# Bounding the gathers in flight on GpSimd: each gather also waits for the landing of the one three before it

### What is the reference?

```python
h = jnp.maximum(_layernorm(x, axis=-1), 0.0)                 # x: (12500, 32)
# inside the layer, for src, dst: (412500,) and edge_attr: (412500, 32)
e_feat = jnp.concatenate([h[src], h[dst], edge_attr], axis=-1)   # (412500, 96)
hid = jax.nn.relu(e_feat @ W1 + b1)                          # W1: (96, 64)
v = hid @ W2 + b2                                            # W2: (64, 32)
x_cand = jax.ops.segment_max(v, dst, num_segments=num_nodes)
out = x + jnp.maximum(x_cand, h)
```

### What was edited?

Before each gather from the fourth on, GpSimd now waits until the gather three before it has landed, and then raises a semaphore, `paced`. The gathers no longer raise one semaphore for each of 16 chunk slots: four semaphores take them in turn, so TensorE, before it turns a chunk, waits on four semaphores (the last four gathers of the chunk, one on each) where it waited on one. The number of gathers and their order are unchanged.

```diff
--- before.py
+++ after.py
@@ -25,6 +25,8 @@
 PRE = 5
 GK = COLS - 1
 LEAD = 2
+LANES = 4
+NEAR = 3
 SA = 14
 SG = 7
 ROUND = 1.5 * 2 ** 23
@@ -185,7 +187,7 @@
         s_names = """const_ready root_ready blocks_ready w_in row_pad pads dst_in firsts_in x_win_in
             cent_done sq_done var_ready std_ready norm_step h_even_done h_stored
             base_step fall_done keep_staged end_staged half_ready end_turned end_kept loc_staged stage_pad zeros_ready term_stored
-            chunk_begun followed feat_turned feat_t_ready edge_hot_ready hid_sum hid_ready val_sum val_ready
+            chunk_begun followed paced feat_turned feat_t_ready edge_hot_ready hid_sum hid_ready val_sum val_ready
             best_half run_ready ends_turned ends_ready ends_split pick_ready best_done best_zero
             check_step worst_ready flag_turned flag_ready
             fin_turned fin_max fin_step out_ready out_done
@@ -193,7 +195,7 @@
             any_in any_gather_begun any_turned any_t_ready any_hid_sum any_hid_ready
             any_val_sum any_val_ready any_begun any_zero any_done any_all_done"""
         S = {n: sem(n) for n in s_names.split()}
-        s_gather = [sem(f"gathered{r}") for r in range(UNROLL)]
+        s_gather = [sem(f"gathered{r}") for r in range(LANES)]
         s_idx = [sem(f"idx_in{n}") for n in range(IDX // RING)]
         s_keep = [sem(f"keep_in{n}") for n in range(2)]
         s_key = [sem(f"key_in{n}") for n in range(2)]
@@ -220,7 +222,7 @@
         AUX = 16 * (2 + FOUR)
         NP, NG = -(-C // TWO), -(-C // FOUR)
         LOOPS = (NP - PRE) // UP
-        TURN = 16 * GK
+        TURN = 16 // LANES * GK
 
         def known(s):
             return isinstance(s, int)
@@ -496,10 +498,15 @@
                 for k in range(GK):
                     if c >= TWO * LEAD or not known(i):
                         follow(i, c // TWO - LEAD, c % TWO * GK + k)
+                    at = GK * c + k
+                    if at >= NEAR:
+                        pool.wait_ge(s_gather[(at - NEAR) % LANES],
+                                     i * (IDX * TURN) + 16 * ((at - NEAR) // LANES + 1))
+                        pool.sem_inc(S["paced"], 1)
                     nc.gpsimd.indirect_dma_start(
                         feat[:, slot, k, :], None, h_dram,
                         bass.IndirectOffsetOnAxis(ap=idx[:, c % IDX, k:k + 1].bitcast(U32), axis=0),
-                    ).then_inc(s_gather[slot], 16)
+                    ).then_inc(s_gather[at % LANES], 16)
 
             begin = UNROLL + (C - UNROLL) % IDX
             for c in range(begin):
@@ -550,7 +557,8 @@
                 pe.wait_ge(S["sel_ready"], i * UNROLL + TWO * v + n)
                 for c in range(TWO * v, TWO * v + n):
                     slot = c % UNROLL
-                    pe.wait_ge(s_gather[slot], i * TURN + (c // UNROLL * TURN + TURN))
+                    for at in range(GK * c + GK - LANES, GK * c + GK):
+                        pe.wait_ge(s_gather[at % LANES], i * (UNROLL * TURN) + 16 * (at // LANES + 1))
                     for b in range(2):
                         to = 2 * P * (c % TWO) + P * b
                         mm = pe.transpose(ps_feat[:, to:to + P],
```

### What does the profiler show before the change?

How to read it: one execution, slowest core, us unless ns; L and a number is a source line. 1 busy time by engine, 2 the same in 40 slices (tenths; PEclk the granted TensorE clock), 3 DMA queues, 4 the chain that set the end, 5 groups by cost and what they waited for, 6 DMA issues and landing times.

```text
span 3705.0 us, 43285 instructions
## 1 busy us (share of the span) xinstructions
PE 2719.1 (73%) x11492; PEld 1940.4 (52%) x11492; DVE 2083.7 (56%) x3562; ACT 740.2 (20%) x1058; POOL 2724.6 (74%) x2852
## 2 busy tenths in 40 slices
PE   2578777787787777877877778778777787787776
PEld 1455555555555555555555555555555555555554
DVE  8455565565555655655555556555555565555655
ACT  5122121111221211112212112112121121221211
POOL 5477777777777777777777777777777777777774
PEclk9788898888888988888889888888888898888988
DMA  5433233232332332323323323233232333332332
GB/s 144 117 68 68 63 68 66 66 66 63 67 67 63 69 66 65 66 63 66 68 63 68 66 65 67 63 67 67 63 68 63 69 66 63 67 67 63 68 60 36
DMA packets 245595, 252.34 MB, mean 68 GB/s; under 512 B 83264, under 2 KB 199478, under 8 KB 239112
## 3 DMA queue, kind: packets, MB, share of 16 engines
q10 hardware_dynamic: 20790, 103.55, 11.4%
q0 software_dynamic: 90784, 46.48, 10.5%
q1 hardware_dynamic: 133938, 101.54, 9.6%
HBM read 239.86 MB, written 11.52 MB: 68 GB/s over the span
## 4 chain that ended last, share of the span: by engine, by line
POOL 49%; issue 18%; PE 13%; DMA 10%; DVE 7%; SPq 1%; POOLq 1%; DVEq 1%; ACT 0%
POOL feat L499 49%; DMA feat<-h_rows,idx 10%; PE ps_spare L589 9%; DVE key_hot L966 1%; PE ps_feat L556 1%; DVE sel_tmp L977 1%; DVE feat L984 1%; PE ps_hid L599 1%; PE ps_hid L601 1%; DVE best L1014 1%; PE ps_picked L631 1%; DVE feat_t L902 1%; PE ps_val L610 0%; DVEq L1008 0%; SPq L321 0%
## 5 line engine op out<-in xcount | busy, mean ns | idle before, releaser
L499 POOL DMA_INDIRECT feat<-h_rows,idx x2821 | 2707.8, 960 | 935.0 <-issue 824.9
L589 PE MATMUL ps_spare<-table,key_hot 128*128 128x448 f32 x5642 | 1416.7, 408 | 31.2 <-DVE key_hot L966 23.6
L589 PEld LDWEIGHTS ps_spare<-table,key_hot 128*128 128x128 f32 x5642 | 1186.3, 216 | 138.7 <-issue 33.1
L977 DVE SCALAR_TENSOR_TENSOR sel_tmp<-off_place,offset,ps_spare 128x448 f32<-128x448 f32 x403 | 274.3, 681 | 1204.9 <-PE ps_spare L589 1201.9
L556 PE MATMUL ps_feat<-ident,feat 128*128 128x128 f32 x806 | 171.1, 317 | 854.3 <-DMA feat<-h_rows,idx 852.5
L556 PEld LDWEIGHTS ps_feat<-ident,feat 128*128 128x128 f32 x806 | 100.9, 156 | 882.5 <-DMA feat<-h_rows,idx 879.1
L741 ACT ACTIVATE hidden<-ps_hid,b_col 128x1024 f32<-128x1024 f32 x202 | 224.8, 1113 | 1372.5 <-PE ps_hid L601 1372.5
L966 DVE TENSOR_TENSOR key_hot<-dst_rows,ps_iota 128x1792 fp32r<-128x1792 f32 x202 | 406.1, 2011 | 21.4 <-DMA dst_rows<-key_rows 21.4
L601 PE MATMUL ps_hid<-edge_hot,term_ring 128*128 128x512 f32 x806 | 411.5, 592 | 0.0
L599 PE MATMUL ps_hid<-feat_t,w_blk 128*128 128x512 f32 x806 | 411.3, 592 | 0.0
L760 ACT COPY feat_t<-ps_feat 64x512 f32<-64x512 f32 x404 | 234.5, 580 | 863.7 <-PE ps_feat L556 861.4
(11 more groups left out here) (125 smaller groups left out, 794.5 us busy)
## 6 DMA issues: line engine op xcount, KB each, us to landing
dst_rows<-loc_rows ACTq DMA_DIRECT2D x98, 512.0 KB
feat_t<-attr_rows_in ACTq DMA_DIRECT2D x98, 512.0 KB
feat<-h_rows,idx POOLq DMA_INDIRECT x2821, 3.3
dst_rows<-key_rows SPq DMA_DIRECT2D x101, 256.0 KB, 3.2
term_ring<-term_rows SPq DMA_DIRECT2D x404, 64.0 KB
dst_rows<-keep_rows SPq DMA_DIRECT2D x100, 256.0 KB
term_rows<-best SPq DMA_DIRECT2D x3, 1792.0 KB
idx<-src_cols_in SPq DMA_DIRECT2D x51, 32.0 KB
```

The lines of the kernel that those rows point to most:

```text
L499: nc.gpsimd.indirect_dma_start(feat[:, slot, k, :], None, h_dram, bass.IndirectOffsetOnAxis(ap=idx[:, c % IDX, k:k + 1].bitcast(U32), axis=0),
L589: mm = pe.matmul(ps_sel, key_hot[:, c // TWO % 2, g, P * (c % TWO):P * (c % TWO) + P], table[half][:, g, :], start=(g == 0 and half == 0), ...
L977: nc.vector.scalar_tensor_tensor(out=sel_tmp[:].rearrange("p (f a) -> p f a", a=SA), in0=off_place[:].unsqueeze(1).broadcast_to([P, D, SA] ...
```

### How long did it take before?

| | before |
|---|---|
| time, median of 3 runs | 3706.08 us (3704.86 to 3710.14) |
| the profiled execution's own time | 3706.82 us |
| its span | 3705.0 us |
| GpSimd (POOL) busy | 2724.6 us (74%) |
| TensorE matmul (PE) busy | 2719.1 us (73%) |
| VectorE (DVE) busy | 2083.7 us (56%) |
| ScalarE (ACT) busy | 740.2 us (20%) |
| gathers | 2821 |
| mean granted TensorE clock | 0.873 of full speed |

### What did the forecast say?

The prediction took GpSimd's issue of gathers as the bound and added 190 us for long landings and 150 us for marginal ones to 3706 us, giving about 4050 us, 8 times in 10 between 3840 and 4330.

### Faster or slower?

Run time went up by 31.8%.

The changed kernel takes 4885.48 us (median of 8 runs, 4879.76 to 4898.09) against 3705.91 us before: a ratio of 1.3184, 95% interval 1.3169 to 1.3198. It is 1180 us slower, where 4050 us was forecast, and lies beyond the upper end of the range, 4330 us.

A forecast was written before the change was run, and what follows sets the result against it.

The forecast's parts named there:

- GpSimd's issue is the bound, and a stall goes to the end in full: GpSimd's gathers and the gaps before them make some 3540 of the 3705 us, so any GpSimd stall adds fully.
- The added instructions and TensorE's additional waits cost nothing: Semaphore instructions hide in GpSimd's 0.30 us gap; three more TensorE waits per chunk fall on an engine idle 8.61 us.
- A median landing of 3.3 us, and one late gather in 28: At the new wait, typical gathers just pass 3.75 us; one near 6.2 us per 28 gathers holds a later one 2.5 us.
- The long landings an artefact of how the trace pairs them: Rival at the new wait: all gathers land within 3.7 us, time stays at 3706 us; chance 0.06 for within 0.2%.
- the way to the other side: The strongest counter-case: long landings are a trace artefact, added instructions hide, time stays 3706 us; within 0.2% given 0.06.
- trust the long landings at two in three: TensorE's start only 3.79 us after its chunk's last gather cast doubt on long landings, cutting their 290 us to 190 us.
- The price of leaving a wait: On GpSimd, starting after a wait ends takes 0.79 us, counted as 0.4 us beyond the normal gap.
- The sum: Gather stalls on GpSimd: 3706 us plus 190 for long landings and 150 for marginal ones, about 4050 us.
- the long and the marginal landings: At the new wait: long, near 6.2 us, cost 190 us; marginal, three or four a period at 0.4 us each, 150 us.

### Why was the prediction wrong?

The main cause of the measured outcome: each gather now waits for the landing of the one three before it, and most gathers that are issued beside the large loads land too late for that. In each group of four chunks the large loads take some 25 us. For some 20 us of these, two of the 16 DMA engines (at the end four) work through the local rows, the terms and the keep rows, and a gather, which has a part on every engine, then lands after 5 to 6.5 us instead of 2.3 to 2.5 us; in the rest all 16 are busy with the edge attributes, and gathers land late as well. GpSimd starts a gather no earlier than 0.77 us after the landing that it waits for, so with three periods of 1.25 us only landings within 3.75 - 0.77 = 2.98 us are free. GpSimd's issue of gathers bounds the kernel, and 731 stalls of 1.70 us over the normal gap add to 1239 us. One of them is the early wait of GpSimd for VectorE (48.8 us), which the kernel before has too (56.6 us), so some 1190 us are new, for the measured 1180 us. With each gather waiting for the twelfth last instead and all added instructions kept, the kernel took 3703.89 us, as before the change. With the wait at the third last and the same bytes loaded over all 16 engines it took 4156.44 us instead of 4885.48.

Point by point:

- *GpSimd's issue is the bound, and a stall goes to the end in full.* Right. The idle time before the gathers grew by 1182 us, and the time by 1180 us.
- *The added instructions and TensorE's additional waits cost nothing.* Right. With all of them kept and the wait moved to the twelfth last gather, the time was within 0.2% of the kernel before.
- *A median landing of 3.3 us, and one late gather in 28.* This is the step that failed. The distribution came from the profile's view of landings in the kernel before (2.2, 3.3 and 6.9 us as least, median and longest), where a chunk's seven gathers share a semaphore and several are in flight. The view takes every 16th increment of that semaphore as a landing, whichever gather it belongs to. Beside the two-engine loads a gather has 14 increments by 2.4 us, and the next gather, 1.25 us behind it, adds its first two some 2.05 us after its own start: the 16th comes at 1.25 + 2.05 = 3.3 us, while the gather's own last part is still to come. Only the seventh gather of a chunk has none behind it to fill the count, and it is the one that was read as a rare late landing of 6.2 us. With a semaphore for each gather in flight, at the same rhythm, the median is 5.1 us, and 72% land too late for a wait on the third last; more than half are over 5 us. If the increments of that run (319 chunks with a full record) are counted as a shared semaphore counts them, the median comes out at 3.3 us and 6% over 5 us, against 5.1 us and 55% by each gather's own landing. In the changed kernel 7.3 gathers stalled for each group of four chunks (731 in 100 groups), not one long and three or four short.
- *The long landings an artefact of how the trace pairs them (the way to the other side).* The pairing was at fault, but the other way: it hid late landings.
- *TensorE's start at 2006.36 us, 3.79 us after the last gather of its chunk, taken as a reason to trust the long landings at two in three.* Misread. The start waited for a semaphore whose last gather starts at 2000.00 us and whose last increment comes at 2006.31 us. This was a landing of 6.31 us that TensorE did wait for, and it spoke for the long landings.
- *The price of leaving a wait, 0.4 us beyond the gap.* Near; the row's 0.79 us less 0.30 us is 0.49 us. From landing to start is 0.77 us, of which 0.30 us are the normal gap. But the same 0.77 us should also have been taken off the three periods, so the free landing is 2.98 us and not 3.75 us; the forecast had a typical 3.3 us just pass.
- *The sum.* 190 and 150 us were forecast for the long and the marginal landings. The direction was right, and the size was about 3.5 times too small, through the number of late gathers above all: 7.3 in a group at 1.70 us each are 12.4 us, where the forecast had some 3.4 us.

How much belongs to which load: behind the first 200 gathers, the changed kernel has 1103 us of stalls. 602 us of them stand behind a gather of which at most four increments are later than 3.0 us, 236 us behind one with all 16 late, and 264 us behind those between. That the loads on few engines make gathers late is shown by the kernel with the same bytes over all engines (4156.44 us), and that just two parts of a gather are late beside them is shown by the increments. That these two parts are on the engines that carry the load is inferred, since the trace does not name the engine of a packet.

Not tried: the loads of the four chunks given in smaller pieces over time, so that the 9 us of a group in which all engines are busy, once the loads run on all 16, would not stand together. Whether that would remove the 450 us that are left over the kernel before (4156.44 against 3708.23) stays open.

### What carries over to other kernels?

Before a wait for a transfer's landing is put on the path that sets the end, take the late landings, not the median, and take them from semaphores with one transfer in flight each. Where several transfers in flight share a semaphore, a landing counted by 16 increments can belong to the next transfer (here 3.3 us was read where 5.1 us was true); only the last increment of the whole set is sure. What is free is the distance in issue periods less the time from landing to start. And look at how many engines each large load runs on: here loads on two of the 16 engines made small transfers with a part on all 16 land after 5 us and more, and nothing showed it until an engine waited for each landing.

### What did the runs show of the hardware?

- A gather of 128 rows of 128 bytes lands 2.3 to 2.5 us after its start on GpSimd when no other load is in progress, 5 to 6.5 us when two engines are occupied by larger loads, and up to 8.6 us in the kernel whose gathers wait for the twelfth last. The Trainium skill, page "DMA: Bandwidth & Descriptors", section "Anatomy of one DMA — SWDGE (gpsimd) path", gives some 2.0 us as the fixed part of a transfer that GpSimd issues; the quiet landings lie a little above that, and the later ones go with the loads beside them.
- Beside loads on two engines, 14 of a gather's 16 increments come within some 2.4 us of its start and two after some 5 us (1202 of 1728 late gathers have exactly two increments later than 3.0 us). With the same loads on all engines, 277 of 437 late gathers have all 16 late.
- From a landing to the start of a gather on GpSimd that waits for it: 0.77 us, the same in nearly all stalls of the changed kernel, and also the least distance when the wait is for the sixth last gather and when the loads run on all engines.
- A wait, a semaphore increment and a register operation in GpSimd's sequence at each gather are hidden in its 0.30 us gap (2821 gathers, no change in time).
